# Grouped cross-attention on float32r row halves, with key maxima three key tiles ahead and the side products inside the key tiles

## The chip, the core and the metric

The kernel runs on one core of a Trainium2 chip. Its engines work side by side and are ordered by semaphores: TensorE (PE in the profile, its weight loads PEld) multiplies into PSUM banks, VectorE (DVE) and ScalarE (ACT) read them, GpSimd (POOL) and SyncE (SP) mostly cast, copy and start DMAs. The metric is the device time of one execution in microseconds (us), over several executions of the whole kernel.

## What is computed

The reference is a chain of four layers on activations of 4 x 512 x 512 and a context of 4 x 1024 x 512: a cross-attention block with an MLP (L0), a recurrent block (L1), a grouped-query cross-attention (L2), another recurrent block (L3). The change touches L2 alone. There, 32 query heads of width 16 share 8 key and value heads, four query heads to each:

```python
q = hidden_state @ Wq + bq                 # 32 heads of 16
k = encoder_hidden_state @ Wk + bk         # 8 heads of 16
v = encoder_hidden_state @ Wv + bv
scores = jnp.einsum('bkgld,bksd->bkgls', q, k) / sqrt(16) + mask
out = jnp.einsum('bkgls,bksd->bkgld', softmax(scores), v) @ Wo + bo
x = out + hidden_state                     # then a layer norm with gamma and beta
```

The mask of this input holds zeros only, which the kernel finds at run time; it then takes the branch without mask operations.

## The kernel before

`grouped_attention` works on one batch of 512 queries and 1024 keys at a time, and inside it on one *group* at a time: one key head with its four query heads. A batch has eight groups (g = 0 to 7), a group has eight *key tiles* of 128 keys (kt = 0 to 7). Keys lie on the partitions of the scores, so the row maximum that the exponential needs is not at hand there. It is computed one group ahead from a second score product: queries on the partitions, 512 keys at a time, 32 products per group (4 heads x 4 query tiles x 2 key halves), each reduced by VectorE to one column of `mx` (`maximum`, L2099 on TensorE, L2299 on VectorE). At the group's end VectorE joins the halves (`combine`, L2307), TensorE turns the 128x16 result over (`turn`, L2105), VectorE negates it and splits it into three bfloat16 parts, and SyncE copies these into three more rows of the query operand `q_st` (L1950), so that the score product (`scores`, L2117) subtracts the maximum by itself.

Queries and keys are split into three bfloat16 parts each by subtracting and casting (VectorE or GpSimd); SyncE writes them out and reads them back stacked on partitions, six pairs of parts in 96 rows (`TERMS`), which with the maximum makes a product of 99 rows.

Per key tile, TensorE makes four score products into two double banks (`score`), ScalarE makes two exponentials of 128x1024 from them (L2454), and TensorE adds the P·V product of the tile before (`weigh`, L2132, float32, four heads in four column groups of 32) to `out_bank`. Four of the next group's maxima lie between them. Results for VectorE pass through a ring of three PSUM banks, `dve_bank`: `take` gives the next bank when the use three before it has been freed.

At the end of the group, behind the turn, TensorE has the *side products*: the weight sums of the group before, spread over the partitions by one product (`normalize`, L2140; VectorE takes a 128x512 reciprocal, L2319), the query projection for a later pair of groups after odd groups (`queries`, L2086), the output projection of a pair after even groups (`project`, L2148). Values and keys of a batch (`values`, `keys`, L2065) and the mean and variance of the layer norm lie inside key tiles of groups 0, 6 and 3, two halves at once. The end of the layer norm (`layer_scale`, L2347 and L2350) comes at the end of group 3 of the next batch. The order of everything is the order of the code: each engine runs the same loops, written out by hand. Groups 0 to 3 of the first batch stand alone; then a loop runs groups 4 to 7 and the next batch's 0 to 3, three times; the last four groups stand behind it.

```python
            for kt in range(KT):
                for unit in range(2):
                    scores(b, g, kt, unit, masked)
                    for i in maxima_of(kt)[unit:unit + 1] if nx else ():
                        maximum(*nx, i, base)
                ...
                if kt > 0:
                    weigh(b, g, kt - 1)
```

## Time and profile before

| | us |
|---|---|
| median of 3 runs | 4982.95 (4974.56 to 4983.11) |
| the profiled execution | 4981.72 |
| its span, first to last instruction | 4980.1 |
| TensorE busy in the span | 4023.7 (81%) |
| VectorE busy | 3444.6 (69%) |
| ScalarE busy | 1499.0 (30%) |
| GpSimd busy | 1803.2 (36%) |

The grouped attention's instructions lie between 2555.2 and 3815.2 us of the span. The page lists the costliest groups of instructions with their count, their busy time, the mean of one and the idle time before them with what ended it. A timeline shows instructions in order of time, equal ones merged. A matmul's duration holds the way through the array; the step from one start to the next is what it costs in a row. A float32 matmul has two records.

### The profile page before, as it was taken

The numbers are of one execution on the slowest core, as the hardware profiler recorded it, in microseconds if no ns is written. First come the engines' busy times: TensorE is split into PE (matmuls) and PEld (weight loads), VectorE is DVE, ScalarE is ACT, GpSimd is POOL, SyncE is SP. The second block draws the span as 40 slices with busy tenths as digits, with TensorE's granted clock in tenths as the row PEclk, the third lists the DMA queues.
The fourth block names the chain that finished last, engine by engine and source line by source line (L and its number), as shares of the span: only waits on it lengthen the run. The fifth ranks groups of instructions, "written<-read, shape, count | busy, mean of one in ns | idle before, by whom it ended". The sixth has DMA issues, their size and how long they took to land. (4 is left out here: it accounts for less than half of the span.)

```text
span 4980.1 us, 51607 instructions
## 1 busy us (share of the span) xinstructions
PE 4023.7 (81%) x15328; PEld 1748.4 (35%) x15394; DVE 3444.6 (69%) x4282; ACT 1499.0 (30%) x2156; POOL 1803.2 (36%) x1195
## 2 busy tenths in 40 slices
PE   6898999699977777775858998988986776877668
PEld 2333333177832222221542232322322222222236
DVE  5766666443248888887547877787884788788954
ACT  1323332321112222222313444444452222222222
POOL 1656655410034545553530100101000554545544
PEclk8999999899989999997888999999998999999879
DMA  3111111100020000001031121302101000000000
GB/s 124 49 38 60 33 49 43 74 1 0 1 79 20 15 15 23 15 15 51 34 124 24 37 64 38 73 13 68 39 11 69 23 15 15 15 23 15 15 35 26
DMA packets 77113, 184.33 MB, mean 37 GB/s; under 512 B 13488, under 2 KB 47024, under 8 KB 70576
## 3 DMA queue, kind: packets, MB, share of 16 engines
q1 hardware_dynamic: 72816, 156.00, 10.6%
q0 software_dynamic: 4032, 25.17, 1.4%
q8 instruction: 121, 1.98, 0.2%
q14 instruction: 144, 1.18, 0.1%
HBM read 140.76 MB, written 39.85 MB: 36 GB/s over the span
## 5 line engine op out<-in xcount | busy, mean ns | idle before, releaser
L2299 DVE TENSOR_REDUCE gq_mx<-gq_dve_bank 128x1 f32<-128x512 f32 x1024 | 640.4, 684 | 159.0 <-PE gq_dve_bank L2099 152.1
L2454 ACT ACTIVATE gq_probs<-gq_score 128x1024 f32<-128x1024 f32 x512 | 497.1, 1021 | 550.3 <-PE gq_score L2117 540.6
L1530 POOL TENSOR_TENSOR at_total<-at_total,at_probs 128x1024 f32<-128x1024 f32 x192 | 449.7, 2376 | 69.3 <-ACT at_probs L1490 69.3
L663 POOL TENSOR_TENSOR L3tm_states<-L3tm_states,L3tm_r 128x512 f32<-128x512 f32 x256 | 332.6, 1302 | 323.9 <-DVE L3tm_states L397 323.0
L663 POOL TENSOR_TENSOR L1tm_states<-L1tm_states,L1tm_r 128x512 f32<-128x512 f32 x256 | 332.5, 1302 | 323.9 <-DVE L1tm_states L397 322.9
L1490 ACT ACTIVATE at_probs<-at_score 128x1024 f32<-128x1024 f32 x256 | 250.9, 1022 | 591.3 <-PE at_score L1202 541.2
L2099 PE MATMUL gq_dve_bank<-gq_k_st,gq_q_st 96*128 96x512 bf16 x1024 | 367.3, 398 | 51.2 <-DMA gq_q_st<-q_parts 25.8
L1371 DVE TENSOR_REDUCE at_mx<-at_dve_bank 128x1 f32<-128x512 f32 x512 | 316.7, 683 | 47.2 <-PE at_dve_bank L1185 45.3
L2117 PE MATMUL gq_score<-gq_q_st,gq_k_st 99*128 99x512 bf16 x1024 | 314.8, 390 | 34.1 <-DMA gq_q_st<-gq_m_part 18.3
L397 DVE TENSOR_TENSOR_SCAN L1tm_states<-L1tm_w,L1tm_states,L1tm_kv_bank 128x512 f32<-128x512 f32 x256 | 325.2, 1271 | 4.0 <-ACT L1tm_w L568 3.9
L397 DVE TENSOR_TENSOR_SCAN L3tm_states<-L3tm_w,L3tm_states,L3tm_kv_bank 128x512 f32<-128x512 f32 x256 | 325.1, 1270 | 4.0 <-ACT L3tm_w L568 3.9
L1992 POOL CAST gq_q_part<-gq_qf 128x512 bf16<-128x512 f32 x16 | 10.2, 639 | 833.0 <-DVEq L2287 818.8
L2132 PE MATMUL gq_out_bank<-gq_probs,gq_v_st 128*32 128x512 f32 x2048 | 279.6, 619 | 4.3 <-issue 3.2
L388 DVE TENSOR_TENSOR L3tm_kv_bank<-L3tm_k,L3tm_kv_bank 128x512 f32<-128x512 f32 x256 | 173.7, 683 | 88.2 <-PE L3tm_kv_bank L254 55.5
L388 DVE TENSOR_TENSOR L1tm_kv_bank<-L1tm_k,L1tm_kv_bank 128x512 f32<-128x512 f32 x256 | 173.7, 683 | 87.0 <-PE L1tm_kv_bank L254 54.6
L1185 PE MATMUL at_dve_bank<-at_k_st,at_q_st 97*128 97x512 f16 x512 | 179.0, 406 | 45.5 <-DMA at_k_st<-k_parts 30.7
L1701 DVE CAST ml_h_hi<-ml_h 128x512 fp32r<-128x512 f32 x64 | 34.2, 534 | 251.5 <-ACT ml_h L1772 251.5
L2099 PEld LDWEIGHTS gq_dve_bank<-gq_k_st,gq_q_st 96*128 96x128 bf16 x1024 | 81.9, 98 | 350.9 <-DVE gq_mx L2299 225.0
L1530 POOL TENSOR_TENSOR at_total<-at_probs 128x1024 f32<-128x1024 f32 x32 | 76.1, 2397 | 349.0 <-ACT at_probs L1490 349.0
L254 PE MATMUL L1tm_kv_bank<-L1tm_v_st,L1tm_rep 128*128 128x512 bf16 x223 | 86.4, 409 | 113.2 <-DVE L1tm_states L397 111.4
L254 PE MATMUL L3tm_kv_bank<-L3tm_v_st,L3tm_rep 128*128 128x512 bf16 x223 | 86.7, 411 | 112.1 <-DVE L3tm_states L397 110.3
L1202 PE MATMUL at_score<-at_q_st,at_k_st 98*128 98x512 f16 x512 | 154.6, 397 | 16.6 <-DMA at_q_st<-at_m_neg 8.9
(410 smaller groups left out, 7979.9 us busy)
## 6 DMA issues: line engine op xcount, KB each, us to landing
at_k_st<-k_parts SPq DMA_DIRECT2D x48, 256.0 KB, 4.5
gq_q_st<-q_parts SPq DMA_DIRECT2D x96, 128.0 KB, 4.8
at_ctxT<-context SPq DMA_DIRECT2D x4, 2048.0 KB, 7.4
k_parts<-at_k_part SPq DMA_DIRECT2D x16, 512.0 KB, 2.6
L1tm_v_st<-v_parts SPq DMA_DIRECT2D x16, 512.0 KB, 3.4
L1cm_mask_b<-L_mask SPq DMA_DIRECT2D x4, 2048.0 KB, 7.2
...
```

Of the source, the lines that this page charges most:

```text
L388: nc.vector.tensor_tensor(bank[:], k[:, ft % 2], bank[:], ALU.mult).then_inc(kv_made, 1)
L397: nc.vector.tensor_tensor_scan(states[j % 8][:, 1:T + 1], w[:, ft % 2], kv_bank[KV_SLOT[ft * RS + j]][:], states[j % 8][:, 0:1], ALU.mult, ...
L663: nc.gpsimd.tensor_tensor(at, at, r[:, ft % 2], ALU.mult).then_inc(rs_done, 1)
L1185: nc.tensor.matmul(take(base)[:], q_st[0:KEEP_ROW + 1, buf, h, qt * P:(qt + 1) * P], k_st[0:KEEP_ROW + 1, buf, h, half * T:(half + 1) * T] ...
L1371: nc.vector.tensor_reduce(mx[:, h, qt, half:half + 1], full(base)[:], AX_X, ALU.max).then_inc(dve_free, 1)
L1490: nc.scalar.activation(probs[i % 4][:], score[unit][:], ACT.Exp, scale=SCALE).then_inc(score_free, 1)
L1530: nc.gpsimd.tensor_tensor(heads, probs[unit][:] if kt == 1 else heads, probs[i % 4][:], ALU.add)\
L2099: nc.tensor.matmul(take(base)[:], q_st[0:TERM_ROWS, g // 2 % 2, g % 2 * G2 + h, qt * P:(qt + 1) * P], k_st[0:TERM_ROWS, g, half * T:(half ...
L2117: mm = nc.tensor.matmul(score[unit][:, j, :], k_st[:, g, kt * P:(kt + 1) * P], q_st[:, g // 2 % 2, h, :], start=True, stop=not masked)
L2132: mm = nc.tensor.matmul(out_bank[32 * h:32 * h + 32, :], v_st[:, kt, g, :], probs[(2 * kt + h // 2) % 4][:, h % 2, :], start=kt == 0, stop ...
L2299: nc.vector.tensor_reduce(mx[:, h, qt, half:half + 1], full(base)[:], AX_X, ALU.max).then_inc(dve_free, 1)
L2454: nc.scalar.activation(probs[i % 4][:], score[unit][:], ACT.Exp).then_inc(score_free, 1)
```

## The change

Products: queries and keys are split into two float32r parts, three pairs of parts make 48 rows (`TERMS`), and with two parts of the maximum 50. The operands stand twice, from partition 0 and from partition 64 (`ROWS`): two of a group's four query heads use the lower row half, two the upper, so that two products follow each other on different row halves and into different banks. Maxima come as pairs: `take_two` takes two banks, with one wait for both.

Order: `maxima_of` makes the maxima three key tiles ahead. Tiles 0 to 4 of a group make the last 20 of the next group, then follow its `combine` and `turn` (tile 5), and tiles 5 to 7 make the first 12 of the group after it. `extras` puts one side product behind the second pair of maxima of a single key tile: weight sums at tile 2, spread at tile 4, turn at tile 5, queries at tile 7 of odd groups, values by halves at tiles 0 and 1 of group 0, keys by halves at tiles 1 and 2 of group 5, the four output products at tiles 0, 1, 3 and 6 of groups 4, 6, 7 and 1, mean and variance at tiles 1 and 6 of group 2. `layer_scale` moves to tile 3 of group 3, ScalarE's root to its tile 1, the squares to group 2 in four pieces.

Normalization: the weight sums are made with 4 columns per query tile (queries on the partitions), their reciprocal is 128x16, and sixteen products of 32 columns spread it; the multiplication reads it from PSUM. The output projection adds straight to the activations. The split of the keys moves to VectorE (two passes per half), that of the queries keeps two of four passes on GpSimd, that of the maxima two of five.

```diff
-TERMS = [(0, 0), (0, 1), (1, 0), (1, 1), (0, 2), (2, 0)]
+TERMS = [(0, 0), (0, 1), (1, 0)]
 TERM_ROWS = HD2 * len(TERMS)
+ROWS = 64
...
+    q_lo = sb("q_lo", [P, T], F32R)
+    q_hi = sb("q_hi", [P, T], F32R)
+    k_part = sb("k_part", [P, 2, T], F32R)
+    k_st = sb("k_st", [ROWS + TERM_ROWS + 2, KV2, S], F32R)
+    q_st = sb("q_st", [ROWS + TERM_ROWS + 2, 2, 2, G2 // 2, T], F32R)
...
-    EARLY = KV2 - 2
-    FIRST = (2 + 2 + MAXES + 1) + START * (MAXES + 1) + 2 + (START - 1) + 2
-    PER = KV2 * (1 + MAXES + 1) + 2 + 2 + KV2 // 2 * (1 + FT) + 2
+    EARLY = 5
+    AHEAD = 3
+    TURN_AT = KT - AHEAD
...
-    def made_pair(b, g, first):
-        if g % 2 or first:
-            return None
-        return (b, g - 3) if g >= 4 else (b - 1, g + KV2 - 3)
-    def maxima_of(kt):
-        return range(MAX_AT[kt], MAX_AT[kt + 1])
+    def extras(g, kt, first=False, last=False):
+        names = {2: ["sums"], 4: ["spread"]}.get(kt, []) if g > 0 or not first else []
+        if kt == TURN_AT and not (last and g == KV2 - 1):
+            names = names + ["turn"]
+        if kt == KT - 1 and next_pair(0, g, last):
+            names = names + ["queries"]
+        if g == 0:
+            names = names + {0: ["values0"], 1: ["values1"]}.get(kt, [])
+        if g == 5 and not last:
+            names = names + {1: ["keys0"], 2: ["keys1"]}.get(kt, [])
+        if g in (4, 6, 7) or g == 1 and not first:
+            names = names + {0: ["out0"], 1: ["out1"], 3: ["out2"], 6: ["out3"]}.get(kt, [])
+        if g == 2 and not first:
+            names = names + {1: ["mean"], 6: ["var"]}.get(kt, [])
+        return names
+    def made_pair(b, g):
+        return {4: (b, 1), 6: (b, 3), 7: (b, 5), 1: (b - 1, 7)}[g]
+    def maxima_of(b, g, kt, last):
+        step, at = (1, kt + AHEAD) if kt < TURN_AT else (2, kt - TURN_AT)
+        if last and g + step >= KV2:
+            return None, ()
+        return group(b, g + step), range(4 * at, 4 * at + 4)
...
+            for half in range(2):
+                sp.wait_ge(k_split, 2 * b + half + 1)
+                for i in range(2):
+                    sp.dma_start(k_parts[i][:, half * T:(half + 1) * T], k_part[:, i].bitcast(F32)).then_inc(k_out, 16)
+            sp.wait_ge(k_out, (b + 1) * 64)
...
+            for i, part in enumerate((q_hi, q_lo)):
+                sp.dma_start(q_parts[i], part[:].bitcast(F32)).then_inc(q_out, 16)
+            sp.wait_ge(q_out, n * 32 + 32)
+            sp.sem_inc(passed, 1)
+            wait(sp, score_full, (b * KV2 + g - 2) * UNITS)
...
+            for i in range(2):
+                for j in range(2):
+                    at = j * ROWS + TERM_ROWS + i
+                    sp.dma_start(q_st[at:at + 1, g // 2 % 2, g % 2].bitcast(F32), m_part[j * 8:(j + 1) * 8, i, :].bitcast(F32))\
+                        .then_inc(m_stacked, 16)
...
+            nc.gpsimd.tensor_copy(q_hi[:], qf[:]).then_inc(q_step, 1)
+            pool.wait_ge(q_step, n + 1)
+            nc.gpsimd.tensor_tensor(q_lo[:], qf[:], q_hi[:].bitcast(F32), ALU.subtract).then_inc(q_split, 1)
...
+        def take_two(base):
+            n = use[0]
+            use[0] += 2
+            pe.wait_ge(dve_free, base + max(n + 2, RING))
+            return dve_bank[n % RING], dve_bank[(n + 1) % RING]
...
+            for j, bank in enumerate(take_two(base)):
+                rows = slice(j * ROWS, j * ROWS + TERM_ROWS)
+                nc.tensor.matmul(bank[:], q_st[rows, g // 2 % 2, g % 2, unit, qt * P:(qt + 1) * P],
+                                 k_st[rows, g, half * T:(half + 1) * T], start=True, stop=True).then_inc(dve_full, 1)
...
-                h = g % 2 * G2 + 2 * unit + j
-                mm = nc.tensor.matmul(score[unit][:, j, :], k_st[:, g, kt * P:(kt + 1) * P], q_st[:, g // 2 % 2, h, :],
-                                      start=True, stop=not masked)
-                if masked:
+                rows = slice(j * ROWS, j * ROWS + TERM_ROWS + 2)
+                mm = nc.tensor.matmul(score[unit][:, j, :], k_st[rows, g, kt * P:(kt + 1) * P],
+                                      q_st[rows, g // 2 % 2, g % 2, unit, :], start=True, stop=not masked)
...
+            for qt in range(QT):
+                mm = nc.tensor.matmul(bank[:, qt * G2:(qt + 1) * G2], raw[g % 2][:, qt * P:(qt + 1) * P],
+                                      weight_sum[:, 0:P:32],
+                                      start=True, stop=True, skip_group_check=True)
...
+            pe.wait_ge(inv_done, b * KV2 + g + 1)
+            bank = take(base)
+            for qt in range(QT):
+                for h in range(G2):
+                    mm = nc.tensor.matmul(bank[32 * h:32 * h + 32, qt * P:(qt + 1) * P],
+                                          inv[:, qt, h:h + 1].broadcast_to([P, 32]), ident[:], start=True, stop=True,
+                                          skip_group_check=True)
...
+                nx, items = maxima_of(b, g, kt, last)
+                scores(b, g, kt, 0, masked)
+                if items:
+                    maxima(*nx, items[0], base)
+                scores(b, g, kt, 1, masked)
                 if kt > 0:
                     weigh(b, g, kt - 1)
                 elif g > 0 or not first:
                     weigh(*before(b, g), KT - 1)
-                for i in maxima_of(kt)[2:] if nx else ():
-                    maximum(*nx, i, base)
-                if kt == 2 and g == KV2 - 2 and not last:
-                    keys(b + 1, base)
-                if g == 3 and not first:
-                    if kt == 2:
-                        layer_mean(b - 1, base)
-                    if kt == 4:
-                        layer_var(b - 1, base)
-            if nx:
-                turn(*nx, base)
-            if g > 0 or not first:
-                normalize(*before(b, g), base)
-            if next_pair(b, g, last):
-                queries(*next_pair(b, g, last), base)
-            if made_pair(b, g, first):
-                project(*made_pair(b, g, first), base)
+                if items:
+                    maxima(*nx, items[2], base)
+                for name in extras(g, kt, first, last):
+                    extra(name, b, g, base, last)
...
+            nc.vector.tensor_scalar(k_part[:, 0], bank[:], c("bk", 0), None, ALU.add).then_inc(k_step, 1)
+            dve.wait_ge(k_step, 2 * b + half + 1)
+            nc.vector.scalar_tensor_tensor(out=k_part[:, 1], in0=bank[:], scalar=c("bk", 0),
+                                           in1=k_part[:, 0].bitcast(F32), op0=ALU.add, op1=ALU.subtract)\
+                .then_inc(dve_free, 1)
...
-            nc.vector.tensor_scalar(m_f[:], bank[0:G2 * QT, 0:P], -1.0, None, ALU.mult).then_inc(dve_free, 1)
+            nc.vector.tensor_scalar(m_part[:, 0], bank[0:G2 * QT, 0:P], -1.0, None, ALU.mult).then_inc(m_step, 1)
+            dve.wait_ge(m_step, n + 1)
+            nc.vector.scalar_tensor_tensor(out=m_part[:, 1], in0=bank[0:G2 * QT, 0:P], scalar=-1.0,
+                                           in1=m_part[:, 0].bitcast(F32), op0=ALU.mult, op1=ALU.subtract)\
+                .then_inc(dve_free, 1)
...
+            nc.vector.reciprocal(inv[:].rearrange("p q h -> p (q h)"), full(base)[:, 0:QT * G2]).then_inc(dve_free, 1)
+            freed(base)
+            dve.sem_inc(inv_done, 1)
         def normalize(b, g, base):
-            wait(dve, att_done, b * KV2 + g)
-            nc.vector.reciprocal(inv[:], full(base)[:]).then_inc(dve_free, 1)
+            nc.vector.tensor_tensor(att[g % 4][:], raw[g % 2][:], full(base)[:], ALU.mult).then_inc(dve_free, 1)
...
+            if g == 1:
+                ins = nc.vector.scalar_tensor_tensor(out=x[:, b, mt], in0=bank[:], scalar=c("bo", mt),
+                                                     in1=x[:, b, mt], op0=ALU.add, op1=ALU.add)
+            else:
+                ins = nc.vector.tensor_tensor(x[:, b, mt], bank[:], x[:, b, mt], ALU.add)
...
+                nx, items = maxima_of(b, g, kt, last)
+                if kt == TURN_AT and not (last and g == KV2 - 1):
+                    combine(*group(b, g + 1), base)
+                    dve.wait_ge(combined, b * KV2 + g + 2)
+                for i in items:
                     maximum(*nx, i, base, masked)
...
+                for name in extras(g, kt, first, last):
+                    extra(name, b, g, base, last)
+                if g == 3 and kt == 3 and not first:
+                    layer_scale(b - 1)
...
-                if g == 3 and not first and kt == 4:
-                    square(b - 1)
-                if g == 3 and not first and kt == 6:
+                if g == 2 and not first and kt in (4, 6):
+                    square(b - 1, range(kt - 4, kt - 2))
+                if g == 3 and not first and kt == 1:
                     root(b - 1)
...
```

TensorE around the last maxima of a group with queries. Before, first groups written out (L2099 maxima, L2117 scores, L2132 P·V, L2105 turn, L2140 weight sums, L2086 queries):

```order
L2117 MATMUL gq_score<-gq_q_st,gq_k_st 128x512 x2
L2099 MATMUL gq_dve_bank<-gq_k_st,gq_q_st 128x512
L2132 MATMUL gq_out_bank<-gq_probs,gq_v_st 32x512 x4
L2099 MATMUL gq_dve_bank<-gq_k_st,gq_q_st 128x512 x2
L2105 MATMUL gq_dve_bank<-gq_ident,gq_mxc 16x128
L2140 MATMUL gq_dve_bank<-gq_raw,gq_weight_sum 128x512
L2086 MATMUL gq_dve_bank<-activations,gq_Wq 128x512 x4
```

Now, from the second pair of tile 4 to tile 5 (L2136 maxima, L2154 scores, L2170 P·V, L2191 spread, L2142 turn):

```order
L2136 MATMUL gq_dve_bank<-gq_k_st,gq_q_st 128x512 x2
L2191 MATMUL gq_dve_bank<-gq_ident,gq_inv 32x128 x16
L2154 MATMUL gq_score<-gq_q_st,gq_k_st 128x512 x2
L2136 MATMUL gq_dve_bank<-gq_k_st,gq_q_st 128x512 x2
L2154 MATMUL gq_score<-gq_q_st,gq_k_st 128x512 x2
L2170 MATMUL gq_out_bank<-gq_probs,gq_v_st 32x512 x4
L2136 MATMUL gq_dve_bank<-gq_k_st,gq_q_st 128x512 x2
L2142 MATMUL gq_dve_bank<-gq_ident,gq_mxc 16x128
```

The turn no longer stands between the last maxima and the next group's scores, and each side product has a tile of its own; scores and maxima alternate as pairs.

VectorE from one group's joined maxima to the next, before (L2307 combine, L2313 to L2259 the three-part split, L2319 and L2321 normalization, L2285 queries, L2299 maxima):

```order
L2307 TENSOR_TENSOR gq_mxc<-gq_mx 128x16
L2313 TENSOR_SCALAR gq_m_f<-gq_dve_bank 16x128
L2253 CAST gq_m_part<-gq_m_f 16x128
L2255 TENSOR_TENSOR gq_m_f<-gq_m_f,gq_m_part 16x128
L2257 CAST gq_m_part<-gq_m_f 16x128
L2259 TENSOR_TENSOR gq_m_part<-gq_m_f,gq_m_part 16x128
L2319 RECIPROCAL gq_inv<-gq_dve_bank 128x512
L2321 TENSOR_TENSOR gq_att<-gq_raw,gq_inv 128x512
L2285 TENSOR_SCALAR gq_qf<-gq_dve_bank,gq_vec 128x512
L2299 TENSOR_REDUCE gq_mx<-gq_dve_bank 128x1 x32
```

Now:

```order
L2364 TENSOR_TENSOR gq_mxc<-gq_mx 128x16
L2356 TENSOR_REDUCE gq_mx<-gq_dve_bank 128x1 x4
L2370 TENSOR_SCALAR gq_m_part<-gq_dve_bank 16x128
L2372 SCALAR_TENSOR_TENSOR gq_m_part<-gq_dve_bank,gq_m_part 16x128
L2356 TENSOR_REDUCE gq_mx<-gq_dve_bank 128x1 x8
L2341 TENSOR_SCALAR gq_qf<-gq_dve_bank,gq_vec 128x512
L2356 TENSOR_REDUCE gq_mx<-gq_dve_bank 128x1 x12
L2380 RECIPROCAL gq_inv<-gq_dve_bank 128x16
L2356 TENSOR_REDUCE gq_mx<-gq_dve_bank 128x1 x8
L2385 TENSOR_TENSOR gq_att<-gq_raw,gq_dve_bank 128x512
```

The 32 reduces in one piece are now four pieces with one side operation between them.

## Rows read from the trace of the kernel before

**Rows 1.** The page, costliest groups: busy us, mean ns, idle before.
```profile
L2299 DVE TENSOR_REDUCE gq_mx<-gq_dve_bank 128x1 f32<-128x512 f32 x1024 | 640.4, 684 | 159.0 <-PE gq_dve_bank L2099 152.1
L2454 ACT ACTIVATE gq_probs<-gq_score 128x1024 f32<-128x1024 f32 x512 | 497.1, 1021 | 550.3 <-PE gq_score L2117 540.6
```

**Rows 2.** Stretches: three batches, one batch, the last, a plain group's two parts.
```profile
core 0: us, PE busy (x) PEld busy (x) DVE busy (x) ACT busy (x) POOL busy (x), PEclk, DMA share, GB/s
2645.09:3503.89 858.80, 772.56 (x3685) 261.63 (x3684) 673.17 (x1054) 400.46 (x424) 68.92 (x77) 0.96 0.19 46
2916.52:3210.65 294.13, 263.68 (x1250) 89.58 (x1249) 231.67 (x359) 135.98 (x145) 24.16 (x27) 0.97 0.20 47
3503.89:3771.19 267.30, 240.98 (x1180) 79.38 (x1178) 204.06 (x316) 135.75 (x144) 10.61 (x12) 0.97 0.09 16
2958.06:2979.85 21.79, 21.79 (x126) 6.38 (x124) 18.86 (x31) 16.05 (x17) 0.00 (x0) 1.00 0.00 1
2979.85:2987.26 7.41, 5.95 (x18) 2.30 (x17) 6.48 (x10) 0.00 (x1) 0.00 (x0) 1.00 0.01 2
```

**Rows 3.** Timeline of TensorE in a plain key tile: start, duration, line, tile.
```profile
2966.94 0.38 PE L2099 MATMUL gq_dve_bank<-gq_k_st,gq_q_st 96*128 96x512 bf16 x1
2967.25 1.06 PE L2132 MATMUL gq_out_bank<-gq_probs,gq_v_st 128*32 128x512 f32 x8
2968.25 0.60 PE L2099 MATMUL gq_dve_bank<-gq_k_st,gq_q_st 96*128 96x512 bf16 x2
2968.69 0.60 PE L2117 MATMUL gq_score<-gq_q_st,gq_k_st 99*128 99x512 bf16 x2
```

**Rows 4.** Timeline of VectorE in the same key tile.
```profile
2968.67 2.48 DVE L2299 TENSOR_REDUCE gq_mx<-gq_dve_bank 128x1 f32<-128x512 f32 x4 [0.35 <-PE gq_dve_bank L2099]
```

**Rows 5.** Timeline at a plain group's end, TensorE and VectorE.
```profile
2981.65 0.39 PE L2105 MATMUL gq_dve_bank<-gq_ident,gq_mxc 128*16 128x128 f32 x2 [1.45 <-DVE gq_mxc L2307]
...
2982.93 3.60 PE L2086 MATMUL gq_dve_bank<-activations,gq_Wq 128*128 x8
2986.53 0.60 PE L2117 MATMUL gq_score<-gq_q_st,gq_k_st 99*128 99x512 bf16 x2
...
2983.41 3.34 DVE L2319 RECIPROCAL gq_inv<-gq_dve_bank 128x512 f32<-128x512 f32 x1
```

**Rows 6.** Timeline of TensorE in the MLP, whose operands are float32r.
```profile
1152.69 0.40 PE L1627 MATMUL ml_act_bank<-ml_xn_hi,ml_fc_hi 128*128 128x512 f32 x1
1152.93 0.40 PE L1628 MATMUL ml_act_bank<-ml_xn_lo,ml_fc_hi 128*128 128x512 f32 x1
```

**Rows 7.** Timeline at a bank's hand-over from VectorE to TensorE.
```profile
3060.53 0.75 DVE L2285 TENSOR_SCALAR gq_qf<-gq_dve_bank,gq_vec 128x512 f32<-128x512 f32 x1
3061.33 0.39 PE L2099 MATMUL gq_dve_bank<-gq_k_st,gq_q_st 96*128 96x512 bf16 x1 [1.05 <-DVE gq_qf L2285]
```

**Rows 8.** Groups of instructions in the steady batch 2916.5 to 3210.6.
```profile
L2065 PE MATMUL gq_dve_bank<-gq_Wv,gq_ctxT 128*128 128x128 f32 x64 | 7.4, 277 | 0.0
L2336 DVE TENSOR_TENSOR activations<-activations,gq_dve_bank 128x2048 f32 x1 | 2.3, 2289 | 2.4 <-PE gq_dve_bank L2155 2.4
L2431 ACT ACT_TABLE_LOAD x1 | 1.3, 1283 | 0.0
```

**Rows 9.** Timeline of the last output products.
```profile
3779.36 10.57 PE L2148 MATMUL gq_dve_bank<-gq_att,gq_Wo 128*128 128x512 f32 x24 [1.40 <-DVE gq_inv L2319]
```

**Rows 10.** Timeline at the loop's end, and the stretch behind it.
```profile
3061.43 3.35 DVE L2347 RECIPROCAL gq_std<-gq_std 128x512 f32<-128x512 f32 x1 [0.15 <-DVE gq_qf L2285]
3064.82 3.16 DVE L2350 SCALAR_TENSOR_TENSOR activations<-activations,gq_vec,gq_std 128x512 f32 x4
3073.52 1.94 ACT L2454 ACTIVATE gq_probs<-gq_score 128x1024 f32<-128x1024 f32 x2 [4.62 <-issue]
...
3067.60:3081.20 13.60, 7.21 (x20) 1.72 (x21) 5.54 (x9) 5.72 (x8) 0.00 (x0) 0.50 0.82 218
```

**Rows 11.** Timeline of SyncE: the query rows' issues.
```profile
3069.20 3.85 SPq L1945 DMA_DIRECT2D gq_q_st<-q_parts  x6
```

348 lines of the change are left out of this document (171 added, 177 removed).

## The prediction

> **What bounds the kernel now.** I read the views from coarse to fine: the costliest groups of the page, the stretches of the grouped-attention stage, one key tile on TensorE and VectorE, the end of a group, the end of a batch. The profiled execution took 4981.72 us, 1.6 more than its span and 1.2 less than the median of the three runs, so a sum made on the trace is a sum on the median.
>
> The page's costliest VectorE line is the row maximum: 1024 reduces of 684 ns each [rows 1]. In the stage, 24 groups (three batches) run from the first exponential of group 0 to that of batch 3 in 858.80 us, the last batch's exponentials take 267.30, and one steady batch of eight groups takes 294.13 [rows 2]. A plain group shows two parts: 21.79 us from its first exponential to the last, TensorE busy throughout, then 7.41 us until the next group's first exponential [rows 2]. Inside the first part TensorE is the limit, not VectorE: a matmul follows the last at 0.22 (0.44 for two, from 2968.25 to 2968.69), the step from a maximum over one P·V product to the next maximum is 1.31 (2966.94 to 2968.25) [rows 3], and VectorE waits 0.35 per tile for TensorE although its four reduces take only 2.48, 0.60 apart [rows 4]. In the second part everything stands in a row: last reduces, turn at 2981.65, weight sums, eight passes of the query product (3.60), first score at 2986.53, while VectorE spends 3.34 in a reciprocal [rows 5].
>
> **The change part by part.** *The plain key tile.* Eight matmuls become four pairs. A float32r 128x512 matmul of the MLP follows the one before at 0.23 (1152.69, 1152.93) [rows 6]. No row shows two row halves: if they run at the same time a pair costs 0.23, if they take turns 0.46. I take 0.23, because the row it is nearest to, P·V, has four head products in four column groups and two passes each, eight records in 1.06 us [rows 3], which is the time of one such product and not of four. By the Trainium skill, "TensorE: Matmul & The Clock Gate", Part 3 (Measured speedup vs the span model), products in different row groups overlap as well, at about 4 ns each; the P·V rows agree for columns, no run shows it for rows; by that the pair is 0.235.
>
> TensorE then needs about 2.0 per plain tile, VectorE 2.4. But three banks in a ring do not let a pair start until all but one of the uses before it are freed, so the tile is a chain through both. From the first pair to the second stand a score pair and P·V: 1.31 + 0.23 = 1.54. The second pair is in VectorE's hands 0.43 after its start (2968.25 to 2968.67 [rows 3, 4], and 0.01 for float32r's 0.40 [rows 6]), its first reduce takes 0.68 [rows 1], and the freed bank starts TensorE 0.06 later (VectorE ends at 3061.28, the matmul starts at 3061.33 [rows 7]). Sum 1.54 + 0.43 + 0.68 + 0.06 = **2.71 per plain tile**, 21.7 per group: what the body takes today. The cheaper matmuls buy nothing by themselves there; they make room. A change of tiling between products costs 0.09 (0.31 in place of 0.22 into P·V) to 0.12 (1.00 in place of two passes of 0.44 out of it) [rows 3]; I use 0.1.
>
> By the Trainium skill, "TensorEngine Tiling (Array Packing)", Key Properties, a change of tiling mode drains the engine; rows 3 agree in sign. If a switch cost the 0.17 by which a 0.38 matmul outlasts its 0.22 spacing, two switches per tile would add 0.14 x 64 x 4 = 36 us to the sum below, an estimate.
>
> *The gap between groups* (7.41 plain, and more with other work in it) goes: the maxima and the turn of the next group are done two key tiles before its first score. What is late next are the side products, now behind the second pair of one tile each. After that pair a side product of length d starts at 1.54 + 0.23 + 0.1, and the next first pair follows at 1.97 + d + 0.23, or, when d is short, when the second reduce of the last pair is freed: 1.54 + 0.43 + 0.60 + 0.68 + 0.06 = 3.31. So a short one adds 0.6 to the tile, a long one d - 0.5.
>
> Per steady batch (eight groups, 64 tiles):
> - 64 x 2.71 = 173.4
> - weight sums, 8: eight weight loads of 128 columns at 0.116 (7.4 us for 64 records [rows 8]) = 0.9, short: 8 x 0.6 = 4.8
> - spread, 8: sixteen products of 32 columns by 128. In four column groups like P·V, a quarter of 1.0 per query tile, is 1.0; one record after another, 32 x 0.116 = 3.7. I take 1.2, nearest to P·V: 8 x 0.8 = 6.4 (up to 26)
> - turn, 8: short, 0.6; the combine in front of that tile's reduces and two 16x128 passes behind them, of five that together took under 1.5 [rows 5], 0.45: 8.4
> - queries, 4: d = 3.44 (3.60 less the last one's 0.16 [rows 5]): 4 x 2.93 = 11.7
> - output products, 16: d = 1.74 (24 records in 10.57 [rows 9]): 16 x 1.21 = 19.4
> - values, 2: 32 x 0.116 = 3.7: 2 x 3.2 = 6.4; keys, 2: 2.93 and a second VectorE pass of 0.9: 7.7
> - layer mean 2.93 + 1.6 (a 128x2048 pass of 2.29 [rows 8] in place of 0.7), variance 2.93: 7.4
> - scale: 3.35 + 3.16 on VectorE alone [rows 10] = 6.5; the root's two table loads of 1.3 [rows 8], mostly in ScalarE's slack (two exponentials are 2.04 [rows 1] of 2.71): 1.0
> - loop end: ScalarE's 4.62 [rows 10] less what the queries hide, with VectorE's own jump now uncovered: 5
> - cold clock: 13.6 us at 0.50 follow the idle time at today's loop end [rows 10]; the 6.5 of the scale and the loop end may each bring some tiles of that: 7
>
> Sum **265.1**, against 294.1 now.
>
> First three batches: 3 x 265.1 less what the first does not have (four output products, mean, variance, scale, root, loop end, cold: 31.7) = 763.6, against 858.80: -95.2. Last: 265.1 less 2 for the loop, 7.7 keys, 5.9 queries, 1.1 turn and 11 tiles without maxima at ScalarE's 2.05 (7.3) = 241.1, against 267.30: -26.2. Behind it one of two output groups (24 records, 10.57 [rows 9]) and the 3.34 reciprocal leave the tail, a spread comes, and part of it was already covered: -8. Ahead of it, by estimate, sixteen pairs take up to 0.2 longer than two single maxima (0.43 + 0.68 + 0.06, more at the half clock there, against 2 x 0.60), twelve maxima of group 1 come in, and the key split gets shorter: +3. Total -126: **4855 us**.
>
> *At nothing:* GpSimd loses two of four passes per query split; it is behind no one. SyncE issues 4 in place of 3 DMAs for the maxima, 16 in place of 13 for the keys of a batch, 8 in place of 7 for the queries. Maxima: two passes after tile 5, four issues, landing; the same chain with three issues fits now between 2983.4 and 2986.53 [rows 5], and 9 us are there. Queries: six issues take 3.85 [rows 11]; from the split, 2 + 4 + 3.85 + about 5 to land = 15 us, against five tiles, 13.6, and the 3.6 or more of side products that each of these groups has in a steady batch. The cover is thin.
>
> **The rivals.** *The halves take turns* (slower). Place: every pair. For it: no row shows two row halves at once. Against: the column groups. Then the way to the second pair is 1.31 + 0.46 + 0.23 = 2.00, the plain tile 3.17, and each long side product adds 0.46 again: 311.7 per batch, 181 more in all: 5035. It decides from a pair of 0.37 on: 46.6 us per batch for 0.23 is 2.0 per 0.01, and the batch has 29 to lose.
>
> *Rows come late.* The 15 us of the query rows or SyncE's queue push the first score or maxima of a group back by 2 us per group: 32 x 2 = 64, 4920. For: the thin cover, and ten of the keys' DMAs stand ahead of the maxima's on SyncE. Against: the side products widen the room.
>
> *The clock falls.* TensorE waits a quarter of each tile; at 0.50 the tile would be about 4.3 and the time about 5250. Against: a stretch where it waited 1.46 of 7.41 kept 1.00 [rows 2].
>
> **How the numbers follow.** Forecast 0.67 (4790 to 4920 with its own bounds: the spread at 3.7, the switches, the cold clock at nothing, the tail), halves in turn 0.17, late rows 0.12, clock 0.04. The range 4790 to 5040 leaves out the clock, part of the halves' case and the forecast's low end. A measurement can tell about 0.2% (10 us) from no change: faster 0.77, same 0.04, slower 0.19.
>
> **What would show it.** Row-half matmuls of one pair starting within 0.05 of each other and pairs at 0.23; a plain tile at 2.7 on ScalarE's exponentials; VectorE with about 0.3 idle per plain tile, waiting for TensorE; gaps between groups under 3 us but for the loop end; tiles with an output product at 3.9, with queries at 5.6; group 3 the longest, by the scale and the jump. Wrong would be: pairs at 0.46 or starts 0.2 apart; waits for DMA before first scores; spread over 2 us; granted clock under 0.9 in the stage.

## The result, and the profile after

| | before | after |
|---|---|---|
| median, us | 4981.56 (4974.56 to 4983.11, 4 runs) | 4930.41 (4922.28 to 4941.32, 4 runs) |
| ratio | | 0.9901, 95% interval 0.988 to 0.9923 |
| span of the profiled execution | 4980.1 | 4930.4 |

The change is faster by 51 us, 1%. The forecast was faster by 126, 4855 us; the time lies inside the range (4790 to 5040), but more than half of the forecast gain did not come.

The stage's groups on the page, beside [rows 1]: VectorE's reduces wait 103.1 us for TensorE, where it was 152.1.

```profile
L2356 DVE TENSOR_REDUCE gq_mx<-gq_dve_bank 128x1 f32<-128x512 f32 x1024 | 658.6, 686 | 137.2 <-PE gq_dve_bank L2136 103.1
L2136 PE MATMUL gq_dve_bank<-gq_k_st,gq_q_st 48*128 48x512 f32 x1024 | 258.0, 500 | 125.9 <-DVE gq_mx L2356 98.2
```

Stretches, as in [rows 2]: three batches, the third of them (a steady one), the last, a plain group of the first batch (group 2, with no side product but sums, spread and turn).

```profile
core 0: us, PE busy (x) PEld busy (x) DVE busy (x) ACT busy (x) POOL busy (x), PEclk, DMA share, GB/s
2659.53:3479.44 819.91, 737.81 (x4578) 293.21 (x4576) 599.48 (x992) 408.94 (x429) 31.67 (x43) 0.96 0.26 57
3199.77:3479.44 279.67, 250.72 (x1556) 99.29 (x1552) 204.12 (x336) 138.75 (x147) 11.18 (x15) 0.96 0.27 58
3479.44:3722.40 242.96, 220.95 (x1472) 87.63 (x1468) 171.26 (x283) 138.38 (x147) 5.67 (x6) 0.99 0.13 23
2720.88:2745.47 24.59, 21.77 (x170) 7.89 (x166) 21.32 (x37) 16.45 (x17) 1.89 (x2) 1.00 0.27 55
```

| us | before | predicted | after | missed by |
|---|---|---|---|---|
| stage's way to the first exponential (ends at) | 2645.09 | +3 | 2659.53, +14.4 | 11.4 |
| first three batches | 858.80 | 763.6 | 819.91 | 56.3 |
| last batch | 267.30 | 241.1 | 242.96 | 1.9 |
| last exponential to the stage's end | 44.05 | -8 | 37.0, -7.0 | 1 |
| behind the stage | 1164.9 | 0 | 1171.0 | 6.1 |

So the loss is in the three batches, and a part in the head (the way from the stage's first instruction to its first exponential). The code behind the stage is the same in both kernels, and the profiled executions of the experiments below scatter by 7 there. The key tile, beside [rows 3, 4] (TensorE, then VectorE; x2 is the pair):

```profile
3217.17 0.50 PE L2136 MATMUL gq_dve_bank<-gq_k_st,gq_q_st 48*128 48x512 f32 x2
3217.51 0.40 PE L2154 MATMUL gq_score<-gq_q_st,gq_k_st 50*128 50x512 f32 x2
3218.45 0.49 PE L2136 MATMUL gq_dve_bank<-gq_k_st,gq_q_st 48*128 48x512 f32 x2 [0.54 <-DVE gq_mx L2356]
3218.78 0.40 PE L2154 MATMUL gq_score<-gq_q_st,gq_k_st 50*128 50x512 f32 x2
3219.11 1.07 PE L2170 MATMUL gq_out_bank<-gq_probs,gq_v_st 128*32 128x512 f32 x8
3220.11 0.50 PE L2136 MATMUL gq_dve_bank<-gq_k_st,gq_q_st 48*128 48x512 f32 x2
3220.54 1.08 PE L2191 MATMUL gq_dve_bank<-gq_ident,gq_inv 128*32 128x128 f32 x32
...
3217.70 2.56 DVE L2356 TENSOR_REDUCE gq_mx<-gq_dve_bank 128x1 f32<-128x512 f32 x4 [0.38 <-PE gq_dve_bank L2136]
```

The order is the predicted one: the first pair (3218.45), score pair, P·V, second pair (3220.11), and the next first pair waits for VectorE's first reduce. But the first pair is followed at 0.33, not 0.23 (3218.45 to 3218.78), the score pair at 0.33 (the sum had 0.31), and the second pair reaches VectorE 0.53 after its start (3217.17 to 3217.70), not 0.43. From the first pair to the second it is 1.66 (3218.45 to 3220.11). With the reduce and the way back, 1.66 + 0.53 + 0.69 + 0.06 = 2.94, and ScalarE's exponentials stand 2.95 apart in plain tiles, where 2.71 was forecast.

The same pair where TensorE does not wait, in a tile with an output product (L2202):

```profile
3237.39 0.50 PE L2136 MATMUL gq_dve_bank<-gq_k_st,gq_q_st 48*128 48x512 f32 x2
3237.85 1.98 PE L2202 MATMUL gq_dve_bank<-gq_att,gq_Wo 128*128 128x512 f32 x4
3239.77 0.50 PE L2154 MATMUL gq_score<-gq_q_st,gq_k_st 50*128 50x512 f32 x2
3240.10 0.40 PE L2136 MATMUL gq_dve_bank<-gq_k_st,gq_q_st 48*128 48x512 f32 x2
3240.34 0.40 PE L2154 MATMUL gq_score<-gq_q_st,gq_k_st 50*128 50x512 f32 x2
```

Behind another pair, a pair is followed at 0.24 (3240.10 to 3240.34); behind a product that uses other rows or columns of the array (another tiling) it is followed at 0.33 (3239.77 to 3240.10). The output product begins 0.46 after the pair's start and takes 1.92 (3237.85 to 3239.77).

The one place where rows come late, at the end of group 5 of each batch that has a next one: SyncE's issues, the first score, and the stretch behind it.

```profile
3392.26 2.68 SPq L1961 DMA_DIRECT2D gq_k_st<-k_parts  x6
3399.34 2.69 SPq L1997 DMA_DIRECT2D gq_q_st<-gq_m_part  x4
...
3411.62 0.80 PE L2154 MATMUL gq_score<-gq_q_st,gq_k_st 50*128 50x512 f32 x2 [3.98 <-DMA gq_q_st<-gq_m_part]
```

```profile
3410.61:3417.41 6.80, 5.79 (x18) 2.17 (x19) 2.58 (x4) 2.54 (x3) 0.59 (x2) 0.50 0.55 159
```

The maximum rows were issued at 3399.34, behind the six key row DMAs, and the first score still had to wait 3.98 for them; TensorE's granted clock is 0.50 for the 6.80 us around it. The scale, beside [rows 10], is 3.34 and 2.74 on VectorE alone:

```profile
3311.86 3.34 DVE L2412 RECIPROCAL gq_std<-gq_std 128x512 f32<-128x512 f32 x1
3315.24 2.74 DVE L2415 SCALAR_TENSOR_TENSOR activations<-activations,gq_vec,gq_std 128x512 f32 x4
```

### The profile page after: what moved, and what is told of

The parts are those of the page before. It is cut to its first block and busy times, and to the rows that moved or that the text cites. A ratio compares the mean times of both kernels' runs of the same rounds, so it can differ in the third digit from the quotient of the medians.

```text
span 4930.4 us, 53834 instructions
## 1 busy us (share of the span) xinstructions
PE 3985.6 (81%) x16610; PEld 1794.6 (36%) x16610; DVE 3336.2 (68%) x4187; ACT 1511.0 (31%) x2168; POOL 1754.0 (36%) x1151
## 5 line engine op out<-in xcount | busy, mean ns | idle before, releaser
L2356 DVE TENSOR_REDUCE gq_mx<-gq_dve_bank 128x1 f32<-128x512 f32 x1024 | 658.6, 686 | 137.2 <-PE gq_dve_bank L2136 103.1
L2136 PE MATMUL gq_dve_bank<-gq_k_st,gq_q_st 48*128 48x512 f32 x1024 | 258.0, 500 | 125.9 <-DVE gq_mx L2356 98.2
L2170 PE MATMUL gq_out_bank<-gq_probs,gq_v_st 128*32 128x512 f32 x2048 | 278.8, 617 | 1.4 <-ACT gq_probs L2531 0.8
L2136 PEld LDWEIGHTS gq_dve_bank<-gq_k_st,gq_q_st 48*128 48x128 f32 x1024 | 100.4, 192 | 403.7 <-DVE gq_mx L2356 370.1
L2154 PE MATMUL gq_score<-gq_q_st,gq_k_st 50*128 50x512 f32 x1024 | 226.3, 440 | 14.5 <-DMA gq_q_st<-gq_m_part 12.0
L1185 PE MATMUL at_dve_bank<-at_k_st,at_q_st 97*128 97x512 f16 x512 | 178.3, 404 | 46.2 <-DMA at_k_st<-k_parts 31.3
L254 PE MATMUL L1tm_kv_bank<-L1tm_v_st,L1tm_rep 128*128 128x512 bf16 x256 | 100.5, 414 | 130.3 <-DVE L1tm_states L397 128.4
L254 PE MATMUL L3tm_kv_bank<-L3tm_v_st,L3tm_rep 128*128 128x512 bf16 x256 | 100.6, 415 | 129.9 <-DVE L3tm_states L397 128.3
```

What stands on the lines that cost most here:

```text
L254: nc.tensor.matmul(kv_bank[KV_SLOT[ft * RS + j]][:], rep[:, j % 4, :], v_st[:, ft % 2, j // 4, :], start=True, stop=True)\
L2136: nc.tensor.matmul(bank[:], q_st[rows, g // 2 % 2, g % 2, unit, qt * P:(qt + 1) * P], k_st[rows, g, half * T:(half + 1) * T], start=True, ...
L2154: mm = nc.tensor.matmul(score[unit][:, j, :], k_st[rows, g, kt * P:(kt + 1) * P], q_st[rows, g // 2 % 2, g % 2, unit, :], start=True, stop ...
L2170: mm = nc.tensor.matmul(out_bank[32 * h:32 * h + 32, :], v_st[:, kt, g, :], probs[(2 * kt + h // 2) % 4][:, h % 2, :], start=kt == 0, stop ...
L2356: nc.vector.tensor_reduce(mx[:, h, qt, half:half + 1], full(base)[:], AX_X, ALU.max).then_inc(dve_free, 1)
```

## The experiments

Each is an edit of the changed kernel. Ratios are to the kernel before on the same chip; the changed kernel's own is 0.9901.

**P·V in two column halves.** Is the plain tile a chain through both engines, or is TensorE full?

```diff
+            cols = slice(half * T // 2, (half + 1) * T // 2)
...
+                mm = nc.tensor.matmul(out_bank[32 * h:32 * h + 32, cols], v_st[:, kt, g, :],
...
+                    weigh(*pv, 0)
                 if items:
                     maxima(*nx, items[2], base)
+                if kt > 0 or g > 0 or not first:
+                    weigh(*pv, 1)
```

> P.V of each key tile in two column halves of 256, one ahead of the second pair of maxima and one behind it; nothing else is changed. Theory of the chain: a plain tile of the changed kernel is 2.95 = 1.66 from the first pair to the second (a score pair and P.V between them) + 0.53 to VectorE + 0.69 reduce + 0.06 back, and the way from the second pair to the next first one has slack. With P.V halved both ways are near 1.28, the pair's own loop (0.53 + 0.69 + 0.06): plain tiles near 2.6, about 40 of 64 per batch gain 0.33, the ones with a long side product lose 0.1 to 0.2 for two more changes of tiling: 4860 to 4885 us. Rival, TensorE itself is full (each change of tiling and each weight load costs its time wherever it stands): plain tiles stay at 2.95 or grow to 3.1: 4930 to 4970 us.

4962.63 us, ratio 0.9964 (0.9952 to 0.9976): slower than the changed kernel. Here both halves start the accumulation in one bank, and the second start drops the first half's product of key tile 0: that part of the computation is changed, all its matmuls run. (The Trainium skill, "PSUM — Partial Sum Buffer", "PSUM: the matmul accumulator", says so: two accumulation groups open at once in the same bank and quadrant can't both set the first flag.) Plain tiles fell to 2.55, as the chain has it, and the tile with the weight sums from 4.13 to 3.55. But the groups with long side products grew (group 7 from 34.5 to 35.6), by up to 0.4 in a tile (one with an output product 4.36 to 4.76): there P·V's second half stands ahead of the side product, and the second pair still waits for VectorE, which has the last side product's bank to add first.

```profile
3256.43 0.64 PE L2172 MATMUL gq_out_bank<-gq_probs,gq_v_st 128*32 128x256 f32 x8
3257.30 0.50 PE L2136 MATMUL gq_dve_bank<-gq_k_st,gq_q_st 48*128 48x512 f32 x2 [0.23 <-DVE gq_mx L2361]
3257.73 0.64 PE L2172 MATMUL gq_out_bank<-gq_probs,gq_v_st 128*32 128x256 f32 x8
3258.18 1.06 PE L2194 MATMUL gq_dve_bank<-gq_ident,gq_inv 128*32 128x128 f32 x32
```

From the second pair to the side product it is 0.89 (3257.30 to 3258.18), against 0.43 above. 26 of 64 tiles carry a long one, so both theories hold, each in its tiles. Also the granted clock was 0.91 to 0.93 from 2900 to 3640 us, against 0.95 to 0.98 in the changed kernel; what that has to do with the split is taken up below.

**Both products of a pair on one row half.** Do the halves run at the same time, and what is it worth?

```diff
-                rows = slice(j * ROWS, j * ROWS + TERM_ROWS)
+                rows = slice(0, TERM_ROWS)
...
-                rows = slice(j * ROWS, j * ROWS + TERM_ROWS + 2)
+                rows = slice(0, TERM_ROWS + 2)
```

> Both products of every pair (maxima and scores) read the lower row half, so heads 2 and 3 of each group are computed with the rows of heads 0 and 1: that part of the computation is changed. Theory: a pair in two halves takes 0.33 in a row since its two weight loads of about 0.1 stand one after the other and are no longer hidden; the halves overlap, but buy only 0.13 over two single products of 0.23. Then here a pair takes 0.46, a plain tile 3.2 (two pairs lie on the way from the first pair to the second), a tile with a long side product 0.5 more: some 22 us per batch, 5010 to 5030 us in all. Rival, the weight loads alone set the pair, overlap buys nothing: the pair stays at 0.33, 4930 us. Rival, the changes of tiling set it: also at 4930 or below.

5338.88 us, ratio 1.0719 (1.0666 to 1.0771): all three were wrong in size.

```profile
2783.08 0.73 PE L2136 MATMUL gq_dve_bank<-gq_k_st,gq_q_st 48*128 48x512 f32 x2
2783.65 0.63 PE L2154 MATMUL gq_score<-gq_q_st,gq_k_st 50*128 50x512 f32 x2
2784.20 1.07 PE L2170 MATMUL gq_out_bank<-gq_probs,gq_v_st 128*32 128x512 f32 x8
```

Two groups as stretches (the columns as above):

```profile
2702.33:2757.27 54.94, 54.94 (x179) 25.55 (x179) 22.80 (x39) 16.98 (x17) 0.00 (x0) 0.52 0.00 1
2757.27:2786.44 29.17, 28.65 (x170) 13.43 (x168) 21.75 (x38) 16.72 (x18) 1.88 (x2) 1.00 0.23 46
```

At full clock a pair takes 0.57 where it took 0.33 (2783.08 to 2783.65), a plain tile 3.40. So a second product that can't overlap adds 0.24, and two halves do run at the same time: their pair takes what one product takes at that place, 0.33, which is 0.10 more than a product in a row. The rest of the loss is the clock: one group took 29.17 at 1.00, another of the same work (and a query product) 54.94 at 0.52, with TensorE busy throughout. What lowered the clock there wasn't tried apart.

**What is the 0.10?** bfloat16 in place of float32r, the same pairs on the same halves.

```diff
-    k_st = sb("k_st", [ROWS + TERM_ROWS + 2, KV2, S], F32R)
+    k_st = sb("k_st", [ROWS + TERM_ROWS + 2, KV2, S], BF16)
...
```

`q_st`, `k_part`, `q_hi`, `q_lo` and `m_part` become bfloat16 in the same way.

> The same pairs on row halves, with the parts of queries, keys and maxima in bfloat16 instead of float32r (less exact scores: that part of the computation is changed; the DMAs of these rows carry half the bytes). Theory: the pair itself takes 0.23 in a row, as predicted, and what was missed is float32r's weight load (0.18 in the records, 0.10 for bfloat16), which shows by 0.1 after a wait and after P.V: here the second pair's result comes 0.43 instead of 0.53 after its start, first pair to score pair 0.23 instead of 0.33, a plain tile 2.70 to 2.78 instead of 2.95, and long side products' tiles 0.2 to 0.4 shorter: 15 to 22 us per batch, with the shorter DMAs 4820 to 4870 us. Rival, row halves or the change of tiling cost it whatever the type: plain tiles stay at 2.9 to 2.95, only the DMAs bring something, 4895 to 4920 us.

4863.78 us, ratio 0.9763 (0.9744 to 0.9781). TensorE in a tile, its weight loads, and a plain group (group 2 of the first batch):

```profile
2711.97 0.39 PE L2134 MATMUL gq_dve_bank<-gq_k_st,gq_q_st 48*128 48x512 bf16 x2
2712.18 0.40 PE L2152 MATMUL gq_score<-gq_q_st,gq_k_st 50*128 50x512 bf16 x2
2712.51 1.07 PE L2168 MATMUL gq_out_bank<-gq_probs,gq_v_st 128*32 128x512 f32 x8
```

```profile
L2134 PEld LDWEIGHTS gq_dve_bank<-gq_k_st,gq_q_st 48*128 48x128 bf16 x978 | 47.5, 93 | 358.9 <-DVE gq_mx L2354 346.8 <-issue 5.9 <-DVE gq_qf L2339 2.9
```

```profile
2697.26:2720.20 22.94, 19.73 (x170) 5.22 (x166) 20.89 (x37) 16.31 (x17) 1.76 (x2) 1.00 0.10 30
```

And the weight loads of the changed kernel:

```profile
L2136 PEld LDWEIGHTS gq_dve_bank<-gq_k_st,gq_q_st 48*128 48x128 f32 x1002 | 97.2, 190 | 363.7 <-DVE gq_mx L2356 357.3 <-issue 2.9 <-DVE gq_qf L2341 2.3
```

The weight load is 93 ns in place of 190, the first pair is followed at 0.21 in place of 0.33, and the plain tiles stand 2.71 apart: the number that the prediction had for float32r. Behind another pair a bfloat16 pair is followed at 0.22, a float32r pair at 0.24 as above, so the type by itself costs little; it is the load, where it isn't hidden. A steady batch takes 265.6 (3144.89 to 3410.50), forecast 265.1. By the Trainium skill, "TensorE: Matmul & The Clock Gate", Weight-path perf modes, the fast weight load is off for FP32 weights; these rows agree, if float32r counts as such. The DMAs carry half the bytes here too, so the late rows are gone (group 5 is 36.1 in place of 43.3) and the first exponential comes at 2640.75; the plain group has no such wait and shows the weight load by itself, 1.65 us per group. In the other groups that ran at a full clock in both kernels bfloat16 saves 0.7 to 1.9. A steady batch is 14 shorter in all (279.7 to 265.6), and 10 of that come from groups 5 and 6, where the late rows were.

Not everything got shorter. In group 1 a tile with an output product still takes 4.36 and the one with the query product 6.00, as in the changed kernel, where 0.2 to 0.4 less was expected. The side product now begins 0.59 after its pair (3181.16 to 3181.75) in place of 0.46, for it waits until VectorE has freed a bank:

```profile
3181.75 1.98 PE L2200 MATMUL gq_dve_bank<-gq_att,gq_Wo 128*128 128x512 f32 x4 [0.21 <-DVE gq_mx L2354]
```

**The late rows.** First the maximum rows ahead of the key rows on SyncE, then the keys two tiles earlier.

```diff
             if not (last and g == KV2 - 1):
                 stack_max(*group(b, g + 1))
+            if g == 5 and not last:
+                stack_early_keys(b + 1)
```

`stack_early_keys` holds the six key row DMAs.

> On SyncE the four DMAs of the maximum rows go ahead of the six key row DMAs of group 5; nothing else is changed. Theory of late rows: in group 5 the key row DMAs (six issues and six transfers of 327 KB) stand ahead of the maximum rows, so group 6's first score waits about 4 us, once in each of three batches, and TensorE's clock then falls for some 7 us: group 5's period falls from 43.3 to 36 to 39, 4910 to 4918 us in all. Rival, the keys' own product and VectorE pass make group 5 long: its period stays over 42, 4928 to 4932 us.

4940.35 us, ratio 0.9922 (0.9906 to 0.9939): no gain. Group 5 fell to 38.96, as expected, and group 6 rose from 32.5 to 39.5 in two of the three batches, for what waits now are the query rows, behind the key rows:

```profile
PE gq_dve_bank L2136 <- DVE gq_mx L2356: 78.1, 110, 5.5
PE gq_score L2154 <- DMA gq_q_st<-gq_m_part: 12.0, 3, 4.5
```

These are the changed kernel's waits of TensorE (us in all, times, longest) between 2670 and 3640, and here those of this run:

```profile
PE gq_dve_bank L2141 <- DVE gq_mx L2361: 75.7, 104, 5.5
PE gq_dve_bank L2141 <- DMA gq_q_st<-q_parts: 11.8, 3, 4.7
```

```diff
-        if g == 5 and not last:
-            names = names + {1: ["keys0"], 2: ["keys1"]}.get(kt, [])
+        if (g, kt) in ((4, KT - 1), (5, 0)) and not last:
+            names = names + ["keys0" if g == 4 else "keys1"]
```

> The two key products of the next batch move from key tiles 1 and 2 of group 5 to key tile 7 of group 4 and key tile 0 of group 5; nothing else is changed. Theory of late rows, as the run with the maximum rows first left it (they come in time when moved ahead, but the key rows then delay the query rows behind them): SyncE's and the DMA queues' work around group 5 is too close together, and two key tiles earlier all of it lands before it is needed. Group 5 from 43.3 to near 36, group 6 stays at 32.5, group 4 grows by 3 to 4: 4 to 7 us per batch, 4908 to 4920 us. Rival, the wait only moves to other rows, as it did there: 4928 to 4938 us.

4904.91 us, ratio 0.9837 (0.982 to 0.9853), better than either theory had it, and no DMA among TensorE's waits. Group 5 is 33.1, group 6 30.2, group 4 grew by 4 to 6. So moving the keys is worth 25 us (the first three batches' stretch, 819.9, is 795.0), some 8.5 per batch: twice the wait of 4 itself. The half clock around the wait and the two key products next to each other go with it; their shares weren't tried apart.

**The lead.** Two key tiles in place of three.

```diff
-    AHEAD = 3
+    AHEAD = 2
```

> The maxima run two key tiles ahead of the group in place of three (the turn goes from key tile 5 to 6); nothing else is changed. Theory of the cover: in the changed kernel the maximum rows land about 7 us after the turn's tile begins, and three tiles (8.7 us or more) cover them except in group 5; with two tiles a first score waits for its rows wherever key tile 7 carries no query product (groups 0, 2, 4, 6): 1 to 3 us each there, 4 to 12 per batch, 4945 to 4975 us. Rival, three tiles are more than is needed and a shorter lead costs nothing: 4925 to 4935 us.

4961.37 us, ratio 0.9952 (0.9937 to 0.9967), as the theory of the cover has it: TensorE's first scores wait 30.2 us for maximum rows, 15 times, in place of 12.0, 3 times.

```profile
PE gq_score L2154 <- DMA gq_q_st<-gq_m_part: 30.2, 15, 4.2
```

**The head.** One of VectorE's two fills of k_st goes to GpSimd (`nc.gpsimd.memset` of the upper half's rows).

> One of the two VectorE fills of the key rows (6.88 us each) goes to GpSimd, beside the other; nothing else is changed. Theory: the second fill is 3.8 us of the 14.4 by which the first exponential comes later than in the kernel before: the key product starts 3.8 earlier, first exponential at about 2655.7, 4926 to 4928 us. Rival, the loads or the key rows set the head: no change, 4930 us.

4928.06 us, ratio 0.989 (0.9872 to 0.9907), first exponential at 2658.26. Counted from the stage's first instruction the head is 101.7, against 104.3 in the changed kernel and 102.9 to 104.4 in the experiments that leave it as it is: 1 to 3 us of the 3.8. The keys began 5.1 earlier, and the wait for the query rows grew by 3.3 (TensorE's waits in the head, the changed kernel and this run):

```profile
PE gq_dve_bank L2136 <- DMA gq_q_st<-q_parts: 26.4, 1, 26.4
PE gq_dve_bank L2102 <- issue: 25.7, 1, 25.7
```

```profile
PE gq_dve_bank L2139 <- DMA gq_q_st<-q_parts: 29.7, 1, 29.7
PE gq_dve_bank L2105 <- issue: 20.6, 1, 20.6
```

The head waits for rows, and most of the fill is hidden behind them. What it is in those DMAs wasn't tried apart; with bfloat16, half the bytes and quicker pairs together, the head is 87.1, 17 shorter.

**The split only where it pays, and the scale on GpSimd.**

```diff
+                halves = 2 if set(extras(g, kt, first, last)) <= {"sums", "spread", "turn"} else 1
```

> P.V in two column halves around the second pair of maxima only in key tiles without a long side product (none, weight sums, spread or turn: 38 of 64 per batch); the other 26 keep it whole; only the first half of a group's first tile starts the accumulation of the bank. Theory: the split takes plain tiles from 2.95 to 2.55 and a plain group from 24.6 to 23.6, and only the tiles with a long side product, where TensorE is full, lost 0.4 by it: some 5 us per batch, 4905 to 4918 us. Rival, what the short tiles win is waited for again in the next ones (DMA rows, the other engines): 4926 to 4935 us.

4923.63 us, ratio 0.9878 (0.9861 to 0.9894).

```diff
...
+            for ft in range(FT):
+                nc.gpsimd.tensor_tensor(x[:, b, ft], x[:, b, ft], std[:], ALU.mult).then_inc(normed, 1)
```

> The four multiplies of the layer scale go from VectorE to GpSimd, gamma into ScalarE's shift; VectorE keeps the reciprocal; nothing else is changed. Theory: the scale stands on VectorE alone, 3.2 of its 6.5 us leave the path, and with a shorter stop TensorE's clock falls for fewer stretches behind it: group 3 from 38 to 32 to 35, three batches and the tail, 4912 to 4921 us. Rival, GpSimd slows VectorE's reads or finishes late for the shift at the end of the loop: 4930 to 4945 us.

4924.68 us, ratio 0.9882 (0.9865 to 0.99). Group 3 fell from 38 to 34.5, but group 2 was 35.6 to 35.8 in all three batches, where the changed kernel has 32.7 in two of three. Both runs gain less than expected and overlap the changed kernel's interval; each is unclear by itself.

**Together.** In bfloat16 with and without the split, in float32r with and without it.

> Four edits at once: bfloat16 parts of queries, keys and maxima (less exact scores), the key products two tiles earlier, P.V split in tiles without a long side product, the layer scale's multiplies on GpSimd. Theory: each removes a wait of its own, so the gains over the changed kernel add: 66 (bfloat16) + 7 (split) + 6 (scale) + some 10 of the 25 of the keys (bfloat16 took the late rows away already): 4835 to 4850 us; plain tiles near 2.45, where VectorE's four reduces (2.40) become the limit. Rival, the split's changes of tiling cost as much as the shorter chain gives: as the version without it, 4845 to 4855 us.

4843.34 us, ratio 0.9717 (0.9701 to 0.9734): the fastest, below both kernels. In a plain tile VectorE runs its reduces on end, here 15 of them, 2.40 per tile; it is the limit there.

```profile
2666.05 9.06 DVE L2369 TENSOR_REDUCE gq_mx<-gq_dve_bank 128x1 f32<-128x512 f32 x15
```

> As the version with all four edits, but P.V whole everywhere: bfloat16 parts, key products two tiles earlier, the scale's multiplies on GpSimd. Theory: 4864 less 10 for the keys and 6 for the scale: 4845 to 4855 us, plain tiles at 2.71, some 7 us above the version with the split. Rival, equal to it or below: 4835 to 4845 us.

4856.0 us, ratio 0.9749 (0.9732 to 0.9767): the split is worth some 0.3% here.

> The three edits that keep float32r: key products two tiles earlier, P.V split in tiles without a long side product, the scale's multiplies on GpSimd. Theory: the gains add, 25 + 7 + 6: 4885 to 4898 us. Rival, they share one wait (the half clock behind group 3 and group 5): 4900 to 4908 us.

4923.62 us, ratio 0.9877 (0.9857 to 0.9896): slower than the keys alone; both expectations missed. So the split is taken out again:

> The keys two tiles earlier and the scale's multiplies on GpSimd, in float32r, with P.V whole everywhere. The three float32r edits together gave 4923.6 and not 4892, at granted clocks of 0.89 to 0.97 in the stage's stretches, where the keys alone had 0.96 to 0.99. Theory, the split is what brings the half clock, so the sum of the other two holds without it: 4895 to 4903 us, clocks as with the keys alone. Rival, the keys and the scale do not add either (they shorten the same wait): 4906 to 4925 us.

4903.35 us, ratio 0.9837 (0.982 to 0.9853), between the two expectations. The granted clock (the number before the DMA share), with the split and then without it:

```profile
3180.00:3460.00 280.00, 260.47 (x1840) 111.26 (x1838) 200.28 (x328) 134.22 (x145) 15.66 (x18) 0.92 0.28 58
3460.00:3640.00 180.00, 170.44 (x1198) 73.93 (x1200) 127.69 (x208) 88.80 (x97) 11.16 (x11) 0.89 0.19 36
```

```profile
3180.00:3460.00 280.00, 258.02 (x1635) 105.79 (x1628) 208.18 (x343) 142.43 (x152) 17.90 (x21) 0.98 0.29 62
3460.00:3640.00 180.00, 162.08 (x1071) 62.09 (x1074) 142.59 (x232) 103.56 (x110) 8.75 (x8) 0.98 0.14 23
```

The split with float32r operands brings the half clock and costs 20 us here. Where the clock stays at 1.00 it still gains: group 2 of the first batch is 23.6 in place of 24.6. But in the third batch groups 0, 2 and 5 take 35.3, 39.0 and 37.1 at 0.85, 0.83 and 0.91, where without it they take 31.3, 33.1 and 33.1 at 1.00. The keys and the scale together give what the keys give alone, so the scale's gain isn't shown. Why the clock falls with the split, and why the split in bfloat16 keeps it (0.96 to 1.00 in the same stretches up to 3460), stays open.

## Why the prediction was wrong, step by step

**The step that failed first** is the price of a pair and its hand-over: "A float32r 128x512 matmul of the MLP follows the one before at 0.23 [...] I take 0.23", and "0.43 after its start [...] and 0.01 for float32r's 0.40". The MLP's products stand in a row and hide their weight loads [rows 6]; a pair in the key tile stands behind a wait or behind P·V and shows 0.10 of it. In a row a pair does take 0.24. The rows to read were there, in the kernel before's weight loads (mean ns) of 128 columns, bfloat16 and, in the MLP, float32r:

```profile
L2099 PEld LDWEIGHTS gq_dve_bank<-gq_k_st,gq_q_st 96*128 96x128 bf16 x989 | 78.2, 98 | 308.6 <-DVE gq_mx L2299 210.3 <-issue 28.1 <-DVE gq_qf L2285 13.0
L1627 PEld LDWEIGHTS ml_act_bank<-ml_xn_hi,ml_fc_hi 128*128 128x128 f32 x256 | 49.1, 192 | 28.0 <-DVE ml_xn_lo L1687 10.5 <-issue 5.9
```

The term was mis-sized by 0.24 per plain tile (2.95 for 2.71), 15.4 us per batch in the sum. The bfloat16 run puts the tile right, at 2.71. That makes the mechanism (a chain through both engines, which the cheaper matmuls don't shorten) right for plain tiles, as the split's 2.55 shows too.

**Too cheap as well** were the long side products: output tiles took 4.2 to 5.0 (forecast 3.9), query tiles 6.0 and more (5.6). Their lengths d were taken too short: an output product takes 1.92, not 1.74, and a query product 3.63, not 3.44. By whole groups, one with a query product and four output products takes 34.5, 9.9 above the plain one, where the sum had 7.8; one with a query product alone is 4.7 to 5.0 above it, where the sum had 2.9. That is some 10 us per batch. The float32r pairs are not the cause: with bfloat16 these groups are still 10.5 and 4.4 to 4.8 above the plain one.

**The rival "rows come late"** was partly true, and the forecast had it at nothing. It named the ten DMAs of the keys ahead of the maximum rows on SyncE, and let "the side products widen the room" against it. It came in one group of eight: the keys' earlier start, which removes the wait, gained 8.5 us per batch and 25 in all, where the rival had 2 per group and 64.

**The head** was forecast at +3 and came at +14.4. A pair of the first maxima takes 1.57 where two single maxima took 1.2: 16 pairs, some 6 us of it. The later rows (the first maxima begin 5 us later) and the maxima of group 1 ahead of the first score go with the rest, by the trace; that share wasn't tried apart.

**Too dear** were the weight sums, the spread and the turn: 1.0 per group together (24.59 less 8 x 2.95), not 2.45, 11.6 per batch; they fill the wait for VectorE. The scale and the loop's end came at 10.5 (groups 3 and 4 of the third batch, 38.0 and 32.9, against 29.6 and 30.9 in the first, which has no scale and no jump back), not 19.5. So the bfloat16 batch's 265.6 is luck as a sum: its long side products are above the forecast, these terms below, and they cancel. The last batch, met within 2 us, is luck too: its plain tiles and its long side products (22 of 64 tiles) are dearer, and its scale, weight sums, spread and turn are cheaper by about as much.

**Right were**: two halves start within 0.01 of each other, most pairs 3 to 4 ns apart; the trace agrees with the Trainium skill, "TensorE: Matmul & The Clock Gate", Part 3, in that, and with its 4 ns. "The halves take turns" is excluded (its price of 311.7 per batch does not come out of its own terms either: 0.46 on 64 tiles and on 26 long ones gives 306.5). The gap between groups is gone: in a plain group the step over the border is one plain tile. The spread takes 1.0 as four column groups (3220.54, 1.08 for 32). "The clock falls" didn't come true as a whole (0.96 in the three batches), but stood nearer than its chance of 0.04 says: the edit with one row half had 0.77 to 0.83, the splits with float32r 0.89 to 0.95 from 2900 us on.
